# A graph network's edge passes: an engine no-op behind each row gather, no added pauses, and relation matmuls on 32-row groups

**Profiler page.** How to read it: one execution, slowest core, us unless ns; L and a number is a source line. 1 busy time by engine, 2 the same in 40 slices (tenths; PEclk the granted TensorE clock), 3 DMA queues, 4 the chain that set the end, 5 groups by cost and what they waited for, 6 DMA issues and landing times. The chain is left out here.

```text
span 9594.7 us, 160825 instructions
## 1 busy us (share of the span) xinstructions
PE 6387.0 (67%) x38290; PEld 5129.4 (53%) x38291; DVE 5242.8 (55%) x13802; ACT 2538.4 (26%) x6808; POOL 6714.0 (70%) x7976
## 2 busy tenths in 40 slices
PE   4977777777756776767765444444445777777777
PEld 3756666666635555555554433333333556665554
DVE  4257777777766666666666322222222566666666
ACT  1333434344344444444443300000001211111111
POOL 0157777777638888888887477777775577777773
PEclk9977777777775555555555655555555687778788
DMA  3333333333312222222221122222222333333332
GB/s 106 153 110 104 100 100 99 99 99 99 96 43 47 47 47 47 47 48 47 47 47 45 46 53 53 53 53 53 53 53 45 93 107 107 106 106 106 106 106 70
DMA packets 379649, 731.23 MB, mean 76 GB/s; under 512 B 169771, under 2 KB 219234, under 8 KB 373127
## 3 DMA queue, kind: packets, MB, share of 16 engines
q0 software_dynamic: 251264, 621.88, 24.7%
q1 hardware_dynamic: 100762, 97.56, 3.1%
q10 hardware_dynamic: 27500, 10.39, 0.4%
HBM read 652.50 MB, written 76.88 MB: 76 GB/s over the span
## 5 line engine op out<-in xcount | busy, mean ns | idle before, releaser
L465 POOL DMA_INDIRECT edges_rows<-kv_typed,edges_idx_r x1568 | 1509.8, 963 | 630.6 <-issue 454.0
L465 POOL DMA_INDIRECT edges_rows<-conv_rows,edges_idx_r x1568 | 1494.5, 953 | 542.2 <-issue 465.6
L465 POOL DMA_INDIRECT edges_rows<-kv_rows,edges_idx_r x1568 | 1485.7, 948 | 508.5 <-issue 410.0
L465 POOL DMA_INDIRECT edges_rows<-gat_rows,edges_idx_r x1568 | 1548.2, 987 | 268.9 <-issue 263.0
L629 PE MATMUL edges_ps_sum<-edges_wv,edges_pick 128*128 128x132 f32 x7040 | 1622.0, 401 | 6.3 <-DVE sums L829 6.3
L1025 PE MATMUL edges_ps_sum<-edges_rows,edges_pick 128*128 x3520 | 877.8, 431 | 1121.8 <-POOLq L475 1056.3
L629 PEld LDWEIGHTS edges_ps_sum<-edges_wv,edges_pick 128*128 128x128 f32 x7040 | 1385.7, 289 | 226.9 <-issue 220.7
L1025 PEld LDWEIGHTS edges_ps_sum<-edges_rows,edges_pick 128*128 128x128 f32 x3520 | 766.4, 323 | 1233.2 <-issue 1233.2
L1122 PE MATMUL edges_ps_q<-q,edges_pick_t 128*128 x3520 | 658.6, 345 | 500.1 <-DVE edges_prod L1185 498.1
L1045 DVE TENSOR_TENSOR sums<-sums,edges_ps_sum 128x129 f32 x440 | 127.7, 290 | 1574.4 <-PE edges_ps_sum L1025 1574.4
L814 DVE TENSOR_TENSOR edges_wv<-edges_rows,edges_wv 128x512 f32<-128x512 f32 x880 | 613.2, 697 | 626.9 <-POOLq L475 353.8
(11 more groups left out here) (345 smaller groups left out, 11222.8 us busy)
## 6 DMA issues: line engine op xcount, KB each, us to landing
kv_typed<-l0pre_out SPq DMA_DIRECT2D x49, 1024.0 KB
edges_rows<-kv_typed,edges_idx_r POOLq DMA_INDIRECT x1568
edges_rows<-gat_rows,edges_idx_r POOLq DMA_INDIRECT x1568
edges_rows<-conv_rows,edges_idx_r POOLq DMA_INDIRECT x1568
edges_rows<-kv_rows,edges_idx_r POOLq DMA_INDIRECT x1568
edges_feat_r<-visit_features ACTq DMA_DIRECT2D x660, 10.0 KB
kv_rows<-l3pre_kv SPq DMA_DIRECT2D x7, 896.0 KB
edges_flag_r<-visit_flags ACTq DMA_DIRECT2D x220, 16.0 KB
```

The source lines that it names most:

```text
L465: pool.indirect_dma_start(rows[:, k, g * width:(g + 1) * width], None, table, bass.IndirectOffsetOnAxis(ap=idx_r[:, k, g:g + 1], axis=0)). ...
```

**Timings so far.**

| what | us |
|---|---|
| median of the runs | 9613.92 |
| profiled execution, its own time | 9596.42 |
| its span | 9594.7 |
| GpSimd busy | 6714.0 (70%) |
| TensorE busy | 6387.0 (67%) |
| VectorE busy | 5242.8 (55%) |
| edges0, first to last gather | 536.8 to 2629.7 |
| edges1, first to last gather | 2827.5 to 5184.9 |
| edges2, first to last gather | 5379.9 to 7353.1 |
| edges3, first to last gather | 7510.7 to 9476.8 |

**Reference program.**

```python
# layer 0 (typed attention): H = 4 heads, D = 32, R = 8 edge types
for r in range(R):
    sel = (etype == r)[:, None, None]
    kw  = kw  + sel * einsum('ehd,hdf->ehf', k[src], rel_att[:, r])
    msg = msg + sel * einsum('ehd,hdf->ehf', v[src], rel_msg[:, r])
a   = (kw * q[dst]).sum(-1) * rel_pri.T[etype] / sqrt_d
att = segment_softmax(a, dst)
agg = segment_sum(msg * att[..., None], dst)
# layer 1 (GAT): softmax over leaky_relu(a_src[src] + a_dst[dst]), sum of xh[src]
# layer 2 (graph convolution): agg = segment_sum(h[src], dst)
# layer 3 (clipped attention): s = exp(clip(K[src].Q[dst] / 4, -5, 5))
#                              wV = segment_sum(V[src] * s, dst); z = segment_sum(s, dst)
```

**Modification.** Three things change. Behind every gather of every pass GpSimd gets `engine_nop()`, an instruction of its own without operands, and the pauses of edges1 go. The gathers of the filling go: group 391 has none, group 390 three, so that 1563 are left in each pass. In l0pre the relation matrices are loaded as one 32-row group for each head without zeros between, and each tile takes 8 matmuls of 32 rows and 256 columns, one PSUM bank for each head, in the place of 4 matmuls of 128 rows and 512 columns; the copies out of PSUM are reordered to fit.

```diff
-def fetch(..., used, slot_free, pause, paused):
-    if pause is not None:
-        nc.gpsimd.memset(pause, 0.0).then_inc(paused, 1)
+def fetch(..., used, slot_free):
     def body(j, k, it):
+        if isinstance(j, int) and j >= NG:
+            return
 ...
-        for g in range(G):
+        for g in range(LAST if isinstance(j, int) and j == NG - 1 else G):
             pool.indirect_dma_start(rows[:, k, g * width:(g + 1) * width], None, table,
                                     bass.IndirectOffsetOnAxis(ap=idx_r[:, k, g:g + 1], axis=0)).then_inc(rows_in[k], 16)
+            pool.engine_nop()
 ...
-            if pause is not None:
-                pool.wait_ge(paused, j * G + (g + 1))
-                nc.gpsimd.tensor_tensor(pause, pause, pause, ALU.add).then_inc(paused, 1)
 ...
# typed_tables (l0pre)
-        rel = p.sb("rel", [P, 2, R, D])
+        rel = p.sb("rel", [P, 2, R, 32])
-        ps_rel = [p.ps(f"ps_rel{j}", [P, 4, D]) for j in range(4)]
+        ps_rel = [p.ps(f"ps_rel{hh}", [P, 2, R, 32]) for hh in range(4)]
 ...
                     for i in range(2):
-                        for half in range(2):
-                            mm = nc.tensor.matmul(ps_rel[2 * i + half][:], kv_t[:, s, i, :], rel[:, i, 4 * half:4 * half + 4, :],
-                                                  start=True, stop=True)
-                    mm.then_inc(rel_made, 1)
+                        for hh in range(4):
+                            head = slice(32 * hh, 32 * hh + 32)
+                            nc.tensor.matmul(ps_rel[hh][:, i], kv_t[head, s, i, :], rel[head, i], start=True, stop=True).then_inc(rel_made, 1)
 ...
-                    for half in range(2):
-                        ins = nc.scalar.activation(out[:, s, 4 * half:4 * half + 4, 1, :], ps_rel[2 + half][:], ACT.Copy)
+                    for hh in (2, 3):
+                        ins = nc.scalar.activation(out[:, s, :, :, 32 * hh:32 * hh + 32], ps_rel[hh][:].rearrange("p i r f -> p r i f"), ACT.Copy)
 ...
-                    for half in range(2):
-                        ins = nc.vector.tensor_copy(out[:, s, 4 * half:4 * half + 4, 0, :], ps_rel[half][:])
+                    for hh in (0, 1):
+                        ins = nc.vector.tensor_copy(out[:, s, :, :, 32 * hh:32 * hh + 32], ps_rel[hh][:].rearrange("p i r f -> p r i f"))
```

More of the change, by code:

```diff
@@ L25 @@
 NGP = NG + 1
+LAST = -(-(E - (NG - 1) * GE) // P)
 NV = -(-(NG + NT - 1) // G) * G
@@ L98 @@
 SLOTS = 14
-PAUSE = 56
 HALF = SLOTS // 2
@@ L446, in supply, with fetch @@
             load(it * SLOTS + n * HALF, n)
-def fetch(nc, pool, res, rows, table, width, idx_r, idx_in, rows_in, rows_ready, used, slot_free, pause, paused):
-    if pause is not None:
-        nc.gpsimd.memset(pause, 0.0).then_inc(paused, 1)
+def fetch(nc, pool, res, rows, table, width, idx_r, idx_in, rows_in, rows_ready, used, slot_free):
     visits = []
     def body(j, k, it):
+        if isinstance(j, int) and j >= NG:
+            return
         if k % HALF == 0:
@@ L476, in fetch, with softmax_pass @@
     groups(pool, body)
-    pool.wait_ge(rows_in[SLOTS - 1], NGP // SLOTS * 64)
-    pool.sem_inc(rows_ready, 1)
-def softmax_pass(nc, name, c, dram, res, table, idx, width, dot, acc, q, hist=None, spare=None, pauses=True):
+    pool.wait_ge(rows_in[(NG - 1) % SLOTS], (NG - 1) // SLOTS * 64 + LAST * 16)
+    pool.sem_inc(rows_ready, NGP - NG + 1)
+def softmax_pass(nc, name, c, dram, res, table, idx, width, dot, acc, q, hist=None, spare=None):
     heads, hd, hw, aw = 4, 32, 33, 132
@@ L489, in softmax_pass @@
         idx_r = p.sb("idx_r", [P, SLOTS, G], I32)
-        pause, paused = (p.sb("pause", [P, PAUSE])[:], p.sem("paused")) if pauses else (None, None)
         feat_r = p.sb("feat_r", [5, 3, 2, GE], BF16)
@@ L549, in _ @@
             def _(pool):
-                fetch(nc, pool, res, rows, table, width, idx_r, idx_in, rows_in, rows_ready, wv_done, slot_free, pause, paused)
+                fetch(nc, pool, res, rows, table, width, idx_r, idx_in, rows_in, rows_ready, wv_done, slot_free)
             @block.tensor
@@ L1007, in _ @@
             def _(pool):
-                fetch(nc, pool, res, rows, table, aw, idx_r, idx_in, rows_in, rows_ready, sum_done, slot_free, None, None)
+                fetch(nc, pool, res, rows, table, aw, idx_r, idx_in, rows_in, rows_ready, sum_done, slot_free)
             @block.tensor
@@ L1090, in _ @@
             def _(pool):
-                fetch(nc, pool, res, rows, table, width, idx_r, idx_in, rows_in, rows_ready, wv_done, slot_free, None, None)
+                fetch(nc, pool, res, rows, table, width, idx_r, idx_in, rows_in, rows_ready, wv_done, slot_free)
             @block.tensor
@@ L1317, in typed_tables @@
         wkv, wqp = p.sb("wkv", [P, T, 2, D]), p.sb("wqp", [P, T, 2, D])
-        rel = p.sb("rel", [P, 2, R, D])
-        pri = p.sb("pri", [P, 4, R])
+        rel = p.sb("rel", [P, 2, R, 32])
+        pri = p.sb("pri", [P, R])
         kv_t = p.sb("kv_t", [P, 2, 2, P])
@@ L1326, in typed_tables @@
         ps_kv, ps_qp = p.ps("ps_kv", [P, 2, 256]), p.ps("ps_qp", [P, 2, 256])
-        ps_rel = [p.ps(f"ps_rel{j}", [P, 4, D]) for j in range(4)]
-        loaded, zeroed, scaled, rel_in, steps, kv_made, kv_copied, rel_made, rel_k, rel_v, q_taken, pre_taken = (
-            p.sem(n) for n in ("loaded", "zeroed", "scaled", "rel_in", "steps", "kv_made", "kv_copied", "rel_made",
+        ps_rel = [p.ps(f"ps_rel{hh}", [P, 2, R, 32]) for hh in range(4)]
+        loaded, scaled, rel_in, steps, kv_made, kv_copied, rel_made, rel_k, rel_v, q_taken, pre_taken = (
+            p.sem(n) for n in ("loaded", "scaled", "rel_in", "steps", "kv_made", "kv_copied", "rel_made",
                                "rel_k", "rel_v", "q_taken", "pre_taken"))
@@ L1340, in _ @@
                 sp.dma_start(skip[:], row_of(w["L0_gnn_skip"])).then_inc(gates_in, 16)
-                sp.dma_start(pri[:].rearrange("p h r -> p (h r)"), row_of(w["L0_gnn_rel_pri"].rearrange("h r -> (h r)"))).then_inc(loaded, 16)
-                sp.wait_ge(zeroed, 1)
                 for hh in range(4):
+                    head = slice(32 * hh, 32 * hh + 32)
+                    sp.dma_start(pri[head, :], w["L0_gnn_rel_pri"][hh:hh + 1, :].broadcast_to([32, R])).then_inc(rel_in, 16)
                     for i, name in enumerate(("L0_gnn_rel_att", "L0_gnn_rel_msg")):
-                        sp.dma_start(rel[32 * hh:32 * hh + 32, i, :, 32 * hh:32 * hh + 32],
-                                     w[name][hh].rearrange("r d f -> d r f")).then_inc(rel_in, 16)
+                        sp.dma_start(rel[head, i], w[name][hh].rearrange("r d f -> d r f")).then_inc(rel_in, 16)
                 def store(t, s, turn):
@@ L1364, in _ @@
             def _(pe):
-                pe.wait_ge(loaded, 80)
+                pe.wait_ge(loaded, 64)
                 pe.wait_ge(scaled, 1)
@@ L1403, in body @@
                     if known(t, 2):
-                        act.wait_ge(rel_made, t - 1)
+                        act.wait_ge(rel_made, (t - 1) * 8)
                     nc.scalar.activation(kv_t[:, s], ps_kv[:, :, 0:P], ACT.Copy).then_inc(kv_copied, 1)
@@ L1410, in body @@
                     nc.scalar.activation(tile(q, t), ps_qp[:, 0, 0:D], ACT.Copy).then_inc(q_taken, 1)
-                    act.wait_ge(rel_made, t + 1)
-                    for half in range(2):
-                        ins = nc.scalar.activation(out[:, s, 4 * half:4 * half + 4, 1, :], ps_rel[2 + half][:], ACT.Copy)
+                    act.wait_ge(rel_made, (t + 1) * 8)
+                    for hh in (2, 3):
+                        ins = nc.scalar.activation(out[:, s, :, :, 32 * hh:32 * hh + 32], ps_rel[hh][:].rearrange("p i r f -> p r i f"), ACT.Copy)
                     ins.then_inc(rel_v, 1)
@@ L1419, in _ @@
                 link = Chain(dve, steps)
-                nc.vector.memset(rel[:], 0.0).then_inc(zeroed, 1)
-                dve.wait_ge(loaded, 80)
+                dve.wait_ge(rel_in, 192)
                 link(nc.vector.tensor_scalar(pri[:], pri[:], float(1.0 / np.sqrt(32.0)), None, ALU.mult))
[L1423 to L1427, removed]
+                nc.vector.tensor_tensor(rel[:, 0], rel[:, 0], bcast(pri[:], [P, R, 32]), ALU.mult).then_inc(scaled, 1)
                 dve.wait_ge(gated, 1)
@@ L1435, in body @@
                 def body(t, s, turn):
-                    dve.wait_ge(rel_made, t + 1)
+                    dve.wait_ge(rel_made, (t + 1) * 8)
                     if known(t, 2):
                         dve.wait_ge(stored[s], turn * 32)
-                    for half in range(2):
-                        ins = nc.vector.tensor_copy(out[:, s, 4 * half:4 * half + 4, 0, :], ps_rel[half][:])
+                    for hh in (0, 1):
+                        ins = nc.vector.tensor_copy(out[:, s, :, :, 32 * hh:32 * hh + 32], ps_rel[hh][:].rearrange("p i r f -> p r i f"))
                     ins.then_inc(rel_k, 1)
@@ L2264, in graph_layers @@
```

(2 more changed lines are left out.)

**Predicted.** Gathers were taken to set the pace in all four edge passes, TensorE to be busy 366 of 407 us in l0pre. Savings 80 + 80 + 50 + 290 + 80 + 20 = 600 us gave 9014 us, range 8700 to 9400.

**Effect.** New time over old: 0.9638, so faster.

The changed kernel takes 9266.38 us (median of 3 runs, 9263.32 to 9269.45), 0.9638 of the time before, with a 95% interval of 0.9616 to 0.966. The profiled span went from 9594.7 to 9267.7 us, 327.0 us less. That is 20.5 us less than the 347.5 us between the medians, because each profile is of one execution: the one of the kernel before took 9596.42 us, 17.5 us under its median, and that of the changed kernel 9269.45 us, 3.1 us over its own.

The account below looks back on a forecast made before the run.

Parts of the forecast that it names:

- six terms: Savings of 80 us in edges2, 80 in edges3, 50 in edges0, 290 in edges1, 80 in l0pre, 20 for filling gathers.
- the 210 us forecast for the no-op: In edges0, edges2, edges3: period falls from 1.25 to 1.20 us, saving 80 us each in edges2 and edges3, 50 in edges0.
- 140 us for the other engines: In edges1: gathers need under 1950 us, TensorE 1638 and VectorE 1450 us with waits between; stage expected about 2090 us.
- held some back for copies and stores: In l0pre: 2 us or more of each of 49 tiles go until copies and stores bind; about 80 us less.
- The way to the other side: Gap of 0.30 us is preparation no-ops cannot hide; they add 0.1 us per period, about 9900 us; chance of slower 0.10.

**Why the prediction was half right.**

The forecast was 9014 us, from a saving of 600 us in six terms, in a range of 8700 to 9400 us. The time was 9266.38 us: the direction held and the time lies in the range, but the saving was 347.5 us. Most of what is missing is one step, the 210 us forecast for the no-op; without it the same sum gives 390 us, 9224 us. That the time lies in the range all the same is due to the range's width.

- The main cause of the gain is that the pauses of edges1, the second edge pass, went: the 128x56 addition on GpSimd behind each gather. With the pauses alone put back the kernel took 9489.71 us, 0.9887 of the time before where the changed kernel is at 0.9638. The mechanism was as forecast: GpSimd paced the pass, and the pause with its gaps was part of each period. The size was 225 us in the profile, not 290. The forecast put the gathers alone at under 1950 us and added 140 us for the other engines. The gathers with their bare gaps take 1542.7 + 445.6 = 1988 us, since the mean gather stayed at 987 ns where 950 was reckoned, and beside them stand 114 us of waits (100 us for slots of the ring, 14 us for rows to land) and a tail behind the last gather that grew by 31 us. The waits are within the 140 us allowed; the shortfall of 65 us is about the 38 us by which the gathers took more than 1950 us and the 31 us of the tail. The pass is now paced in part by the gathers and in part by the compute that frees the ring.
- The no-op was to cut the gap of 0.30 us between gathers to about 0.25 us and save 210 us in edges0, edges2 and edges3. This step failed. It rested on one reading: the gather behind a pause starts after 0.16 us, so a cheap instruction there would leave 0.16 us. The changed kernel shows 0.30 us with 6252 no-ops executed, and without them the kernel took 9269.21 us, 0.9641 of the time before against 0.9638, no difference that the runs resolve. The reading of the 0.16 us itself was sound for an instruction that does work: behind an addition of one column the gap was 0.15 us. But that addition takes 0.21 us, and 0.38 us then stand between gathers. The no-op does not act as such an instruction.
- The row groups of 32 rows in l0pre, the phase that makes the tables, were to save 80 us and saved 107 us. With the old matmuls alone put back the kernel took 9373.18 us. The four heads' matmuls do run side by side: 3.60 us became 1.15 us, and a tile went from 7.38 to 5.18 us, 2.2 us times 49 tiles. The forecast held some back for copies and stores, and they did not bind. The Trainium skill's page "TensorEngine Tiling (Array Packing)" gives, under Theoretical Speedup, up to four times where the small dimension is 32 or less; the trace shows 3.60 / 1.15 = 3.1 times for these matmuls.
- The gathers of the filling were put at 5 us in each pass, 20 us in all. This term was too large, as far as the traces tell. With these gathers put back two passes took 5 to 7 us longer from first to last gather than in a kernel without them and with the same median gather, but each stretch from one pass's first gather to the next pass's, or to the end, was only 0.5 to 2.4 us longer than in the changed kernel: 8844.5 against 8838.3 us in all, about 6 us. In the times it is 9274.25 against 9266.38 us, 0.9659 against 0.9638 of the time before, with overlapping intervals.
- The way to the other side, a no-op that adds 0.1 us to each period, did not come: with and without the no-ops it is 8838.3 and 8838.8 us from the first gather to the end, so no cost can be seen either.

**What to carry to other kernels.**

An idle gap that is shorter behind another instruction is no gain by itself: add up the gap before that instruction, the instruction and the gap behind it, and compare the sum with the bare gap. When a paced engine is let go, look up who stands behind its ring: the part that the next engine cannot follow comes back as waits for slots and as a longer tail. Independent small contractions on row groups paid in full in l0pre, where TensorE was the stage's limit (busy 366 of 407 us) and the copies had slack.

**What the runs showed of the hardware.**

`engine_nop` behind a gather has no row in the profile and leaves the gap at 0.30 us, though the instruction count shows that it is executed. A short addition on GpSimd took 205 ns in the median for 128x1 elements and 290 ns for 128x56, so 56 times the length cost only 85 ns more.

The pauses also slowed VectorE. Its multiplication of 128x132 elements in edges1 (the fading of the sums) took 361 ns with the pauses, 288 ns without them and 358 ns with them put back. In the trace of the kernel before, those that overlap a pause took 373 ns in the mean, and those that overlap none 288 ns. Its longer multiplication, of 128x512 elements, hardly moved: 703 ns before and 697 ns after. The Trainium skill's page "SBUF — State Buffer" (Terms, shared port pair) says that VectorE and GpSimd arbitrate for one pair of ports and that the loser blocks for a whole instruction; the 73 ns agree with that, and so do one-column pauses of 0.44 us among those of 0.21 us. Beside the one-column pauses VectorE's shorter multiplication took 289 ns, so the short ones do not slow it; no run here isolates the port.
